# Order of the folds, row buffers, weight signals and early weight loads in the two wide attentions

**Trace summary.** One profiled execution on the slowest core, in us unless ns is written; L12 is line 12 of the kernel. 1 busy time (PEld: TensorE's weight loads), 2 busy tenths in 40 slices (PEclk: granted clock), 3 DMA queues, 4 the chain that ended last, 5 costly groups with the idle time before them and its releaser, 6 DMA issues. The chain is left out here.

```text
span 2274.5 us, 25489 instructions
## 1 busy us (share of the span) xinstructions
PE 1790.0 (79%) x8502; PEld 1385.6 (61%) x8506; DVE 1288.2 (57%) x2976; ACT 677.7 (30%) x1173; POOL 459.4 (20%) x393
## 2 busy tenths in 40 slices
PE   4599558999654589869985798543799879899998
PEld 4488557888422344336654687532598554599985
DVE  4477557544586835458444676303587057666654
ACT  1133226666232210012311232111333131144540
POOL 0000044554244220012110000023000102322214
PEclk9799679999776689979997899566899969999999
DMA  3600147665200021010103000045100040055536
GB/s 115 214 0 1 49 141 206 181 177 154 81 19 19 1 61 51 10 54 1 38 20 112 25 1 0 1 129 154 50 0 1 21 146 3 12 156 166 158 96 100
DMA packets 159169, 166.16 MB, mean 73 GB/s; under 512 B 42564, under 2 KB 129854, under 8 KB 159067
## 3 DMA queue, kind: packets, MB, share of 16 engines
q1 hardware_dynamic: 149627, 140.32, 19.9%
q0 software_dynamic: 9440, 24.53, 5.2%
HBM read 126.96 MB, written 38.76 MB: 73 GB/s over the span
## 5 line engine op out<-in xcount | busy, mean ns | idle before, releaser
L470 PE MATMUL att_ps_O<-att_N,att_PT 128*128 128x256 f32 x640 | 145.7, 383 | 0.5
L604 ACT COPY att_PT<-att_ps_PT 128x512 f32<-128x512 f32 x96 | 66.6, 693 | 240.6 <-PE att_ps_PT L457 237.4
L447 PE MATMUL att_ps_S<-att_M,att_xT 128*128 128x512 f32 (+1 forms) x576 | 126.6, 375 | 8.7 <-DVE att_xT L518 8.7
L470 PEld LDWEIGHTS att_ps_O<-att_N,att_PT 128*128 128x128 f32 x640 | 119.0, 190 | 17.7 <-issue 1.3
L447 PEld LDWEIGHTS att_ps_S<-att_M,att_xT 128*128 128x128 f32 x576 | 102.6, 197 | 29.7 <-DVE att_xT L518 10.0
L2195 PE MATMUL m_ps_H<-xT,m_S 128*128 128x512 f32 x256 | 114.4, 600 | 2.4 <-POOL m_tok_t L2152 2.4
L524 DVE TENSOR_REDUCE att_mx<-att_ps_S 128x16 f32<-128x1232 f32 x48 | 69.2, 1442 | 63.2 <-PE att_ps_S L447 52.5
L1933 DVE TENSOR_TENSOR m_Y<-m_ps_O,m_b 128x256 f32<-128x256 f32 x58 | 24.2, 423 | 138.5 <-PE m_ps_O L1826 138.2
L3218 PE MATMUL cv_ps_X<-cv_Z,cv_F 128*128 128x512 f32 (+1 forms) x240 | 82.5, 505 | 13.7 <-DVEq L3282 8.6
L1762 POOL DMA_INDIRECT m_X<-token_rows,m_source x58 | 67.5, 1164 | 114.9 <-PE m_ps_T L1800 78.3
L2259 PE MATMUL m_ps_H<-m_XTh,m_Wh 128*128 128x320 f32 x256 | 82.1, 321 | 8.1 <-DVE m_Wl L2482 6.4
(11 more groups left out here) (569 smaller groups left out, 4414.6 us busy)
## 6 DMA issues: line engine op xcount, KB each, us to landing
m_W<-in_L_ffn_ew SPq DMA_DIRECT2D x48, 512.0 KB, 5.1
m_W<-in_L_ffn_w SPq DMA_DIRECT2D x40, 512.0 KB, 4.5
slot_outputs<-m_Y SPq DMA_DIRECT2D x45, 256.0 KB, 2.3
xT<-in_L_ffn_w SPq DMA_DIRECT2D x18, 512.0 KB, 4.8
slot_rows<-zeros SPq DMA_DIRECT2D x29, 256.0 KB
scratch<-fold_rows SPq DMA_DIRECT2D x4, 1232.0 KB
att_N<-scratch SPq DMA_DIRECT2D x4, 1152.0 KB
token_rows<-xn SPq DMA_DIRECT2D x8, 512.0 KB, 2.9
```

Source lines behind the costliest of these rows:

```text
L447: last = nc.tensor.matmul(ps_S[:, lo:hi], xT[of_x][:, j, k, :], M[of_m][:, k, b, lo:hi], start=(q == 0), stop=(q == len(terms) - 1 and sco ...
L470: last = nc.tensor.matmul(ps_O[:, 0:D], PT[:, j, k, :], N[:, b, k, :], start=(k == 0), stop=(k == HJC - 1))
L604: nc.scalar.copy(PT[:, j, lo:hi, :], ps_PT[:, lo * P:hi * P].rearrange("p (k n) -> p k n", n=P))\
```

**Old kernel.**

| | before |
|---|---|
| median of three runs | 2281.12 us (2277.81 to 2283.87) |
| profiled execution | 2276.28 us, span 2274.5 us, mean granted clock 0.875 |
| TensorE matmul busy | 1790.0 us (79%) |
| VectorE busy | 1288.2 us (57%) |
| ScalarE busy | 677.7 us (30%) |
| GpSimd busy | 459.4 us (20%) |
| DMA | 166.16 MB, mean 73 GB/s |

**Reference program.**

```
K = ctx @ Wk;  V = ctx @ Wv                      # per batch, 77 x 1024
M[h] = Wq[:, h] @ (K[:, h] * 64**-0.5).T         # 256 x 77
N[h] = V[:, h] @ Wo[h, :]                        # 77 x 256
x = x + sum_h softmax(norm(x) @ M[h]) @ N[h] + bo
```

**Modification.** The steps go in the order V, N, K, Q, M instead of K, V, Q, M, N. Each weight has its own signal, each batch its own row buffer and store signal, and the steps use eight PSUM banks instead of four. ScalarE evicts V, K, Q and every second step of N; VectorE the other steps of N and the low part of M. In layer 0, the setup stage issues the loads of the four weights around that of x, no longer waits for x, and the statistics are taken after N. In layer 2 the loads are issued at the start of the fold, in the order V, Wo, K, Q.

```diff
-            sp.dma_start(ctx_rows[:, :, :], ctx_in.rearrange("b j d -> j b d")).then_inc(loaded.handle, 16)
-            sp.dma_start(c.x[:, :, :], x.rearrange("b (t p) d -> p (b t) d", p=P)).then_inc(loaded.handle, 16)
-            sp.wait_ge(loaded.handle, 32)
+            sp.dma_start(ctx_rows[:, :, :], ctx_in.rearrange("b j d -> j b d")).then_inc(ctx_loaded.handle, 16)
+            load_weights(sp, "vo")
+            sp.dma_start(c.x[:, :, :], x.rearrange("b (t p) d -> p (b t) d", p=P)).then_inc(x_in.handle, 16)
+            load_weights(sp, "kq")
+            sp.wait_ge(ctx_loaded.handle, ctx_loaded.at(16))
...
-    loaded, filled, mm, ev = c.sig("fold_loaded"), c.sig("fold_filled"), c.sig("fold_mm"), c.sig("fold_ev")
-    rounded = c.sig("fold_rounded")
-    stored = c.sig("fold_stored")
+    filled, mm, rounded = c.sig("fold_filled"), c.sig("fold_mm"), c.sig("fold_rounded")
+    by_act, by_dve, N_in = c.sig("fold_by_act"), c.sig("fold_by_dve"), c.sig("fold_N_in")
+    arrived = {n: c.sig(f"fold_W{n}_in") for n in "vokq"}
+    stored = [c.sig(f"fold_stored{b}") for b in range(B)]
+    BANKS = 8
 
 
     TRIPLES = [range(g + odd, min(g + 6, HEADS), 2) for g in range(0, HEADS, 6) for odd in range(2)]
     PAIRS = [range(g + odd, g + 4, 2) for g in range(0, HEADS, 4) for odd in range(2)]
+    steps = [("V", m) for m in range(NI)] + [("N", (b, g)) for b in range(B) for g in PAIRS]
+    steps += [("K", m) for m in range(NI)] + [("Q", m) for m in range(0, NI, 2)]
+    steps += [("M", (k, g)) for k in range(KD) for g in TRIPLES]
+    FIRST_N, FIRST_K, FIRST_Q = NI, NI + B * len(PAIRS), 2 * NI + B * len(PAIRS)
+    FIRST_M = FIRST_Q + NI // 2
+    by_vector = [kind == "M" or kind == "N" and n % 2 == 1 for n, (kind, at) in enumerate(steps)]
+
+    def taken(eng, n):
+
+        one = by_dve if by_vector[n] else by_act
+        eng.wait_ge(one.handle, one.at(by_vector[:n + 1].count(by_vector[n])))
+
...
-        rows = c.sb(st, "fold_rows", [J, HEADS, D])
-        ps = c.ps(st, "fold_ps", [P, 4, 512])
+        rows = c.sb(st, "fold_rows", [J, B, HEADS, D])
         stats = TokenStats(c, st, c.x)
+
+        def load(sp, names):
+            for n in names:
+                to, a, p = {"v": (Wv, wv, KC), "o": (Wo, wo, P), "k": (Wk, wk, KC), "q": (Wq, wq, P)}[n]
+                sp.dma_start(to[:, :, :], a.rearrange("(k p) n -> p k n", p=p)).then_inc(arrived[n].handle, 16)
+
+        if first:
+            first(load)
+        ps = c.ps(st, "fold_ps", [P, BANKS, 512])
         block = st.enter_context(nc.Block())
-
-        steps = [("K", m) for m in range(NI)] + [("V", m) for m in range(NI)] + [("Q", m) for m in range(0, NI, 2)]
-        steps += [("M", (k, g)) for k in range(KD) for g in TRIPLES]
-        steps += [("N", (b, g)) for b in range(B) for g in PAIRS]
-        n_kvq = 2 * NI + NI // 2
-        n_m = KD * len(TRIPLES)
-        n_nb = HEADS // 2
 
         @block.sync
         def _(sp):
-            sp.dma_start(Wk[:, :, :], wk.rearrange("(k p) n -> p k n", p=KC)).then_inc(loaded.handle, 16)
-            sp.dma_start(Wv[:, :, :], wv.rearrange("(k p) n -> p k n", p=KC)).then_inc(loaded.handle, 16)
-            sp.dma_start(Wq[:, :, :], wq.rearrange("(k p) n -> p k n", p=P)).then_inc(loaded.handle, 16)
-            sp.dma_start(Wo[:, :, :], wo.rearrange("(k p) n -> p k n", p=P)).then_inc(loaded.handle, 16)
-
+            if not first:
+                load(sp, "vokq")
             for b in range(B):
-                sp.wait_ge(ev.handle, ev.at(n_kvq + n_m + (b + 1) * n_nb))
-                sp.dma_start(scratch[b, 0:HJ, :].rearrange("(h j) d -> j h d", j=J), rows[:, :, :])\
-                    .then_inc(stored.handle, 16)
-                sp.wait_ge(stored.handle, stored.at(16 * (3 * b + 1)))
-                if b == 0:
-                    sp.wait_ge(filled.handle, filled.at(1))
-                full = HJ // P
+                last_of_b = FIRST_N + (b + 1) * len(PAIRS) - 1
+                taken(sp, last_of_b - 1)
+                taken(sp, last_of_b)
+                sp.dma_start(scratch[b, 0:HJ, :].rearrange("(h j) d -> j h d", j=J), rows[:, b, :, :])\
+                    .then_inc(stored[b].handle, 16)
+            sp.wait_ge(filled.handle, filled.at(1))
+            full = HJ // P
+            for b in range(B):
+                sp.wait_ge(stored[b].handle, stored[b].at(16))
                 sp.dma_start(N[:, b, 0:full, :], scratch[b, 0:full * P, :].rearrange("(c p) d -> p c d", p=P))\
-                    .then_inc(stored.handle, 16)
-                sp.dma_start(N[0:HJ - full * P, b, full, :], scratch[b, full * P:HJ, :]).then_inc(stored.handle, 16)
-                sp.wait_ge(stored.handle, stored.at(16 * (3 * b + 3)))
+                    .then_inc(N_in.handle, 16)
+                sp.dma_start(N[0:HJ - full * P, b, full, :], scratch[b, full * P:HJ, :]).then_inc(N_in.handle, 16)
+            sp.wait_ge(N_in.handle, N_in.at(32 * B))
 
         @block.gpsimd
         def _(pool):
...
-            pe.wait_ge(loaded.handle, loaded.at(64))
             for n, (kind, at) in enumerate(steps):
-                bank = ps[:, n % 4, :]
-                if n >= 4:
-                    pe.wait_ge(ev.handle, ev.at(n - 3))
-                if n == n_kvq:
-                    pe.wait_ge(ev.handle, ev.at(n_kvq))
+                bank = ps[:, n % BANKS, :]
+                if n >= BANKS:
+                    taken(pe, n - BANKS)
+                if n in (0, FIRST_N, FIRST_K, FIRST_Q):
+                    one = arrived[{"V": "v", "N": "o", "K": "k", "Q": "q"}[kind]]
+                    pe.wait_ge(one.handle, one.at(16))
+                if n in (FIRST_N, FIRST_M):
+                    taken(pe, n - 1)
...
+        def rows_of(n, at):
+            b, g = at
+            return rows[:, b, g[0]:g[-1] + 1:2, :], ps[0:J, n % BANKS, :].rearrange("p (h d) -> p h d", h=2)
+
         @block.scalar
         def _(act):
-            stats.square_roots(act)
+            a = nc.scalar
             for n, (kind, at) in enumerate(steps):
-                if kind == "M":
-                    act.wait_ge(mm.handle, mm.at(n + 1))
-                    high, bank = folded(0, ps[:, n % 4, :], at)
-                    nc.scalar.copy(high, bank).then_inc(rounded.handle, 1)
+                if n == (FIRST_Q if first else FIRST_N):
+                    stats.square_roots(act)
+                if by_vector[n] and kind != "M":
+                    continue
+                bank = ps[:, n % BANKS, :]
+                act.wait_ge(mm.handle, mm.at(n + 1))
+                if kind == "K":
+                    last = a.activation(KT[:, at, :], bank[:, 0:BJ], ACT.Copy, scale=64 ** -0.5)
+                elif kind == "V":
+                    last = a.copy(VT[:, at, :], bank[:, 0:BJ])
+                elif kind == "Q":
+                    last = a.copy(WqT[:, at:at + 2, :], bank[:, :].rearrange("p (m d) -> p m d", m=2))
+                elif kind == "N":
+                    last = a.copy(*rows_of(n, at))
+                else:
+                    high, part = folded(0, bank, at)
+                    a.copy(high, part).then_inc(rounded.handle, 1)
+                    continue
+                last.then_inc(by_act.handle, 1)
 
         @block.vector
         def _(dve):
 
-            stats.all_tiles(dve)
-            stats.finish(dve)
+            def statistics():
+                if first:
+                    dve.wait_ge(c.sig("x_in").handle, c.sig("x_in").at(16))
+                stats.all_tiles(dve)
+                stats.finish(dve)
+
+            if not first:
+                statistics()
             for n, (kind, at) in enumerate(steps):
-                bank = ps[:, n % 4, :]
+                if first and n == FIRST_K:
+                    statistics()
+                if not by_vector[n]:
+                    continue
                 dve.wait_ge(mm.handle, mm.at(n + 1))
-                if kind == "K":
-                    last = nc.vector.tensor_scalar(KT[:, at, :], bank[:, 0:BJ], 64 ** -0.5, None, ALU.mult)
-                elif kind == "V":
-                    last = nc.vector.tensor_copy(VT[:, at, :], bank[:, 0:BJ])
-                elif kind == "Q":
-                    last = nc.vector.tensor_copy(WqT[:, at:at + 2, :], bank[:, :].rearrange("p (m d) -> p m d", m=2))
-                elif kind == "M":
-                    dve.wait_ge(rounded.handle, rounded.at(n - n_kvq + 1))
-                    low, part = folded(1, bank, at)
-                    last = nc.vector.tensor_tensor(low, part, folded(0, bank, at)[0], ALU.subtract)
+                if kind == "M":
+                    dve.wait_ge(rounded.handle, rounded.at(n - FIRST_M + 1))
+                    low, part = folded(1, ps[:, n % BANKS, :], at)
+                    last = nc.vector.tensor_tensor(low, part, folded(0, ps[:, n % BANKS, :], at)[0], ALU.subtract)
                 else:
-                    b, g = at
-                    if b == 1 and g[0] == 0:
```

(51 more changed lines are left out.)

**Estimate beforehand.** The prediction took the two folds to be chains of waits, bound by no engine's work. Saving 39 us in the first and 30 in the second, 69 off 2281 us, it named 2213 us, 2200 to 2228 with chance 0.8.

**Outcome.** Change in run time: -2.9%.

The kernel with the change takes 2214.89 us (median of four runs, 2212.52 to 2219.60) against 2282.49 us in the runs beside it (2277.81 to 2285.93): a ratio of 0.9705, 95% interval 0.9686 to 0.9725, or 67.6 us less.

A forecast was written before the change was run, and what follows sets the result against it.

The forecast's parts named there:

- 39 and 30 us: Savings forecast for the two folds: first attention at about 41 instead of 80, second at about 1227.5 instead of 1257.9.
- The first matmul waits for the last weight; with a signal per weight V starts some 9 us earlier in the second fold: Second fold's start: first weight lands 5.7 us after issue, Wo 13.0, so V can start at about 1194 instead of 1203.22.
- In the first fold V starts at about 8 us: First fold's start: weights are also asked for before x, so V starts at about 8 us, 18 earlier.
- A second row buffer takes out a 7 us wait in each fold: N's evictions in both folds: a row buffer per batch removes the 7 us wait and its refill bubble, about 8.
- K, Q and M, about 16 us, cover the 14 us store and load, so M's last eviction ends the fold: Each fold's end: with N first, the steps behind it hide the 14 us trip through memory, and M comes last.
- 40 us from first matmul to last eviction, less 8 for the buffer, are 32: Length of each fold's steps: 40.0 us before, less about 8, gives 32, added to starts at 8 and 1194.
- The term for the buffer: In the sum for each fold's steps: about 8 us taken off 40.0 for the row buffer per batch.
- Slower through a lower granted clock later on: Attention and later stages: TensorE, its pauses gone, loses over 3% of the rest, about 2290 us; slower had chance 0.02.

**Why the prediction was right, and where its steps were not.**

The main cause: before the change both folds were chains of waits (for the last of four weights, for the only row buffer, and for N's rows to go through memory and back), and the change shortened them by 35.7 us (first attention at 44.29 instead of 80.01 us) and 29.1 us (second fold 40.57 instead of 69.71 us). These 64.9 us are the gain, within the spread of the rest of the program: the medians differ by 67.6 us, the two profiled executions by 60.6. The prediction said 39 and 30 us, a sum of 69, which from 2281 us gives 2212; it named 2213 us, and 2214.89 was measured.

Undoing one part of the changed kernel at a time, with the others kept, lengthened the two folds together by 25.7 us for the order (N last again instead of before K, Q and M), 20.3 us for the signal per weight (TensorE waits for all four weights again) and 12.4 us for the row buffer per batch (one buffer again). Prices taken so need not add up to the gain, as the waits can hide behind each other; that they come to 58.4 of 64.9 us is no account of every microsecond. Asking for the weights in the setup was not undone by itself: with TensorE waiting for all four weights, the first fold's first matmul came at 22.05 us instead of 25.94 before the change, an estimate of 3.9 us for it. The eight banks and the shared eviction were not tried by themselves either. What is seen of them is that N, from its first matmul to its last eviction, took 18.9 us in the first fold before (47.04 to 65.96) and 7.9 after (18.35 to 26.24); the wait for the buffer is 7.1 of these 11.0 us. In the timeline before, VectorE alone evicted N, 0.61 us for each step, and M had waited 1.36 us for Q's eviction:

```profile
...
40.02 2.18 PE L335 MATMUL fold_ps<-fold_KT,fold_WqT 64*128 64x154 f32 x24 [1.36 <-DVE fold_WqT L373]
...
48.24 4.86 DVE L382 COPY fold_rows<-fold_ps 77x512 f32<-77x512 f32 x8
...
64.67 1.29 DVE L382 COPY fold_rows<-fold_ps 77x512 f32<-77x512 f32 x2 [0.42 <-PE fold_ps L341]
...
```

Point by point:

- *The first matmul waits for the last weight; with a signal per weight V starts some 9 us earlier in the second fold.* Right: it started 5.7 us after the first load's issue instead of 15.1. With TensorE waiting for all four weights again it moved by 9.7 us and the attention by 9.2.
- *In the first fold V starts at about 8 us.* Wrong, it was 11.0, and by the sum this is most of the 3.3 us by which the first fold came out longer than forecast. The failed step was to take the weight's landing, 7.1 us, for the start. V had to wait for the setup block's end, and that block could not end before SyncE had issued its last loads: the issue of Wk took 7.02 us. With the loads of Wk and Wq moved into the next block V started at 7.08 and the attention 2.15 us earlier.
- *A second row buffer takes out a 7 us wait in each fold.* The size is near, the working is not: with one buffer put back the folds grew by 6.7 and 5.7 us. TensorE waited 5.1 and 5.9 us for it and then took 7.4 us for K instead of 4.5; in the second fold 2.1 us from before the buffer's use came on top, and slack in front of the attention absorbed 5.3 us.
- *K, Q and M, about 16 us, cover the 14 us store and load, so M's last eviction ends the fold.* The hiding is right and is the largest part: with N last again the attention waits 18 us in each fold and the kernel takes 2238.9 us. That it covers all of it was wrong, clearly so in the second fold. From N's last eviction K, Q and M took 14.1 us there (K, no longer the first step, 4.47 us instead of 6.9), and the trip took 19.9, not 14. The 14 us were those of one batch by itself. Now both batches' rows are on their way at once: the second batch's store landed 10.9 us after its issue, where a store by itself had taken 7.0 before the change. Without the second batch's trip that fold took 35.19 us and M ended it. In the first fold it was 17.0 against 18.1 us.
- *40 us from first matmul to last eviction, less 8 for the buffer, are 32.* It took 32.2 us in the first fold (11.03 to 43.19) and 29.0 in the second (1158.44 to 1187.46). The term for the buffer was too small: N alone became 11 us shorter in either fold. In the first fold the other steps took 3 us more, so 32 came out by luck: M waited 3.18 instead of 1.36 us for Q's eviction, because the statistics had been put behind N and ScalarE takes their square roots before that eviction, and M then ran at a granted clock of 0.74. It cost that fold little, as the trip ended some 0.6 us after M. In the second fold the 3 us and the trip's 5.4 us largely cancel, so the 30 us forecast for it met 29.1 partly by luck.
- *Slower through a lower granted clock later on.* It did not come: the mean granted clock was 0.875 before and 0.877 after, and the rest of the program took 2129.0 us, within the 2124.8 to 2132.5 us of the same code in the other profiles.

**What to carry to other kernels.**

When a stage has a product that must travel through memory, make that product first and put the independent work behind it; then compare the trip of all of it together, not of one piece, with the work that is to cover it. Give each load its own signal and order the loads as the steps use them. A load issued early is free only if the block that issues it is not held by the issue: issue what is not needed first in a later block, where its issue delays nothing. When work is moved out of the way of one step, as the statistics here out of N's, look at which step it stands ahead of now.

**What the runs showed of the hardware that was not expected.**

Issuing a load is not always short. The load of Wk behind context, Wv, Wo and x (3956 KB) took SyncE 7.02 us to issue, where the other loads of the setup took 0.34 to 0.71; begun 2.3 us later, its issue ended at the same time (9.73 against 9.79 us). The loads of N's last rows, 80 KB, took 0.59 us to issue before the change and 3.22 and 1.51 us in the first fold after it, with the other batch's transfers under way. That the queue takes no more until it has worked off what is ahead fits these numbers; what it can hold was not measured.

The stores of N's rows, from 77 partitions, left the DMA engines at a share of 0.70 with one store under way (236 GB/s, 1182.5 to 1186.5 us in the changed kernel with one row buffer put back) and 0.73 with two, where the loads of 128 or 96 partitions filled them. By stretches of the kernel after (length, granted clock, DMA share, GB/s):

```profile
26.80:29.80 3.00, 1.00 0.73 249
...
13.00:20.00 7.00, 1.00 1.07 315
```

The first stretch has the two stores, the second the loads of x, Wk and Wq. A second store in flight thus moved hardly more bytes per microsecond (249 against 236 GB/s), and the trip of two batches took longer than that of one. The Trainium skill, page DMA: Bandwidth & Descriptors, section "Why a DMA increments its semaphore by 16 and not by 1", says that a transfer is split over the largest number of engines up to 16 that divides the slowest dimension of both its sides. For 77 that would be 11, an estimated share of 0.69; the 0.70 and 0.73 agree with it. No run here split the store otherwise, so that this is the cause is not shown.

A wait of TensorE can cost more than its length: after 5.9 us of idling for the single row buffer it ran K at a mean granted clock of 0.59, between the levels of 1.2 and 2.4 GHz, and took 7.42 instead of 4.47 us; the stretch after it was at 1.00. The Trainium skill, page TensorE: Matmul & The Clock Gate, section "What's actually happening", says that "the default state is throttled, and activity releases the throttle"; these numbers agree. Shorter waits were less regular. After the same 3.2 us without a matmul M took 6.48 us in the first fold of the changed kernel and 4.86 in that of the kernel in which TensorE waited for all four weights, in this order (length, busy, granted clock, DMA share, GB/s):

```profile
34.80:41.40 6.60, 6.48 (x64) 0.74 1.01 305
...
46.00:51.00 5.00, 4.86 (x64) 1.00 0.94 286
```
